# Attention and gated feed-forward on eight cores: the opening rebuilt around early fp32 scores

## The chip, the cores and the metric

The program runs on 8 cores of one Trainium2 chip; each core computes one batch element of 8, with 512 positions of 256 features, and no core talks to another. The time is that of the slowest core, in microseconds (us). Before the change it is 237.08 us, the median of 3 runs (236.79 to 237.42).

## The reference, cut to what matters

```
x = x + attn(layernorm(x))          # 32 heads of 8 dims, S = 512
  q, k, v = x @ wq.T, x @ wk.T, x @ wv.T      (split into heads)
  scores  = q . k / sqrt(8) + rel_bias[clip(j - i + 63, 0, 126)]
  ctx     = softmax(scores) @ v ;  return ctx @ wo.T
x = x + ffn(layernorm(x))
  w_hat = sign(w) * scale where |w| rounds up to scale, else 0, per group of 64
  gate, up = x @ w_hat.T ;  h = rms_norm(silu(gate) * up) ;  return h @ w_hat_p.T
```

## The kernel before, in words

The engines are TensorE (PE), VectorE (DVE), ScalarE (ACT), GpSimd (POOL) and SyncE (SP, which only issues DMAs). Every engine runs its instructions in order; all waits are semaphores written by hand.

**Units and blocks.** The 32 heads form 8 groups of 4, and 16 units of 2. A unit's scores are needed twice. First as 8 *score tiles* (2 heads x 4 query tiles, 128x512, `scores`, line 804): VectorE adds the Toeplitz bias `toep` and takes the row maximum (`maxima`, 717, instruction 727). GpSimd splits the maxima into three bf16 parts (`split_max`, 692), TensorE transposes them (`max_T`, 811), ScalarE copies them out of PSUM (`copy_max`, 748) and SP writes them by DMA into rows 120 to 122 of `q_op` (`max_in_rows`, 651). Then as 4 *score blocks* (unit, key tile): `shifted` (817, the matmul at 828) computes the transposed scores minus the maximum, `near` (833) adds the bias near the diagonal, `exponentials` (761) takes exp of 128x1024, and `values` (853) multiplies by v, once per group and key tile.

**Operands.** The scores use q and k split into three bf16 parts each, 72 rows per head, plus constant rows for the far bias. `project_qkv` (330) makes four fp32 chunks of q and k (two groups each, PSUM banks 3 to 6, line 607). ScalarE writes the first part (`head`, 565), VectorE the two others (542 to 546), SP sends the parts to DRAM (`parts_to_dram`, 395), and `load_queries` and `load_keys` (245, 256; three DMAs each) bring them back in the row order of `q_op` and `k_op`, which hold four groups (slots). The constant rows are VectorE copies of 64x2048 (`static`, 486), two for each slot. All four chunks, the v projection (`project_v`, 842) and the copies run ahead of the first score; block (0,0) waits for all of them.

**Order.** `tensor_order` (88) writes TensorE's program out: score tiles run ahead of the blocks by the table `AHEAD`. Score tiles, transposes and the sums of the weight steps share three PSUM banks in rotation (`rotation`, 66); each turn waits until the turn three before it has been read. `MAX_AT` says ahead of which tile of the next unit a unit's transpose stands: 3 for the first two, then 6. ScalarE's program follows the same list (`magnitudes` of weight step b ahead of what follows at tile (2 + b, 3), 290). So an early wait of ScalarE holds its later copies and exponentials.

**Weight steps.** The ternary weights are made in 12 steps of 128x512 beside attention: ScalarE takes |w| and sign (295, 296), TensorE the group sums (300), VectorE the scale and a comparison (307, 312), GpSimd four products after the unit's split (317 to 324, the last one increments `hat_ready`). |w| and sign have two buffers, so:

```
if b >= 2:
    act.wait_ge(hat_ready, b - 1)
```

GpSimd does step b after unit 3 + b, and issues the loads of raw weights (`load_raw`, 384) after the splits of units 1 to 6.

After the last block come the output projection, the second layer norm and the feed-forward layer, which the change leaves as they are.

Of the kernel before, what the change touches and what calls it, by code (L numbers as in the profile page):

```python
# [5 lines left out]
BF16 = mybir.dt.bfloat16  # L6
# [38 lines left out]
RAWS = STEPS // RAW_STEPS  # L45
LN_EPS = 1e-5
# [8 lines left out]
MAX_AT = (3, 3) + (6,) * (NP - 2)  # L55
# [32 lines left out]
def tensor_order():  # L88
# [77 lines left out]

def place(u, s):
# [4 lines left out]
def build(nc, x, wqk_t, wv_t, wo_t, rel_x, w_gu, w_p, eyes, fixed, out):  # L172
    with ExitStack() as ctx:
# [9 lines left out]
        d["wqk"] = sb("wqk", [P, C, 2 * D])  # L183
        d["x_sb"] = sb("x_sb", [P, T, D])
# [17 lines left out]
        for name in ("near_ready", "ids_ready", "parts_ready", "bias_ready", "v_copied", "key_rows_set", "far_rows_set",  # L202
                     "zeros_set", "dve_own", "v_w_in", "ones_set", "pool_own", "wo_in", "ext_read"):
# [7 lines left out]
        projections = project_qkv(nc, d, sb, sem, x, wqk_t, wv_t, wo_t, rel_x, w_gu, w_p, eyes, fixed)  # L211
        for name in ("sync_later", "load_raw", "load_wo"):
# [54 lines left out]
def quantisation(nc, d, sb, sem):  # L267
# [3 lines left out]
    w_abs = sb("w_abs", [P, 2, WB], BF16)  # L271
    w_sgn = sb("w_sgn", [P, 2, WB], BF16)
# [37 lines left out]
    def over_half(dve, b):  # L310
        dve.wait_ge(scale_ready, b + 1)
        nc.vector.scalar_tensor_tensor(out=w_over[:, b % 2], in0=w_scale[:, b % 2], scalar=0.5 + 2.0 ** -9,  # L312
                                       in1=w_abs[:, b % 2], op0=ALU.mult, op1=ALU.is_lt).then_inc(over_ready, 1)
# [16 lines left out]
def project_qkv(nc, d, sb, sem, x, wqk_t, wv_t, wo_t, rel_x, w_gu, w_p, eyes, fixed):  # L330
# [31 lines left out]
    qk_w_in = sem("qk_w_in")  # L362
    fixed_in = sem("fixed_in")
# [906 lines left out]
```

## Time and profile before

The profiled execution took 237.19 us; the span of its slowest core, from first to last instruction, is 235.3 us.

| stage | us from the span's start | what runs |
|---|---|---|
| opening | 0 to 30.6 | layer norm, projections, operands to DRAM and back |
| units 0 to 3 | 30.6 to 59.0 | first scores and blocks |
| units 4 to 14 | 59.0 to 161.6 | scores, blocks and 12 weight steps |
| rest of attention | 161.6 to 191.6 | unit 15, then blocks alone |
| output and feed-forward | 191.6 to 235.3 | |

A unit is said to end when GpSimd starts its split (line 697). "PEclk" is the granted clock of TensorE: 1.00 is 2.4 GHz, 0.50 is 1.2 GHz.

### The profile page before, as it was taken

The numbers are of one execution on the slowest core, as the hardware profiler recorded it, in microseconds if no ns is written. First come the engines' busy times: TensorE is split into PE (matmuls) and PEld (weight loads), VectorE is DVE, ScalarE is ACT, GpSimd is POOL, SyncE is SP. The second block draws the span as 40 slices with busy tenths as digits, with TensorE's granted clock in tenths as the row PEclk, the third lists the DMA queues.
The fourth block names the chain that finished last, engine by engine and source line by source line (L and its number), as shares of the span: only waits on it lengthen the run. The fifth ranks groups of instructions, "written<-read, shape, count | busy, mean of one in ns | idle before, by whom it ended". The sixth has DMA issues, their size and how long they took to land.

```text
span 235.3 us, 3864 instructions; the slowest of 8 cores (231.0 to 235.3 us)
## 1 busy us (share of the span) xinstructions
PE 193.4 (82%) x1345; PEld 77.8 (33%) x1356; DVE 153.2 (65%) x400; ACT 106.5 (45%) x171; POOL 97.5 (41%) x162
## 2 busy tenths in 40 slices
PE   2689668969759959785997987989699978899993
PEld 0454411212212212221222222222122225788882
DVE  1867799775965674794886996898820088922321
ACT  2032300163274353536656567575447871453340
POOL 3431001220893646488366676586500002432432
PEclk9999775556995695999799999999859999999998
DMA  5712520572220522042032022010100200000101
GB/s 117 142 15 72 167 97 26 178 239 75 89 94 18 147 94 79 15 144 72 0 105 68 0 94 78 1 56 16 46 26 0 71 0 0 0 3 1 46 3 45
DMA packets 8209, 14.94 MB, mean 64 GB/s; under 512 B 1428, under 2 KB 4605, under 8 KB 8189
## 3 DMA queue, kind: packets, MB, share of 16 engines
q1 hardware_dynamic: 6445, 10.37, 14.9%
q0 software_dynamic: 944, 3.41, 4.7%
q10 hardware_dynamic: 800, 0.91, 1.5%
q8 instruction: 11, 0.18, 0.3%
q14 instruction: 9, 0.07, 0.1%
HBM read 10.65 MB, written 3.93 MB: 62 GB/s over the span
## 4 chain that ended last, share of the span: by engine, by line
PE 43%; POOL 17%; DVE 16%; ACT 8%; DMA 8%; issue 6%; ACTq 1%; POOLq 0%; DVEq 0%
PE ps L828 10%; DVE ps L727 8%; PE ps L858 7%; PE ps L808 6%; PE ps L1159 6%; PE ps L1172 5%; ACT probs L768 4%; DMA q_op<-max_rows 4%; PE ps L837 4%; POOL w_dif L318 3%; POOL w_dif L323 3%; POOL w_dif L317 3%; POOL w_guT L324 3%; DMA eyes<-in_eyes 3%; PE ps L595 2%
## 5 line engine op out<-in xcount | busy, mean ns | idle before, releaser
L727 DVE CUSTOM_DVE_ANT_0 ps<-ps,toep 128x512 f32<-128x512 f32 x128 | 85.9, 712 | 31.1 <-PE ps L808 30.6
L768 ACT ACTIVATE probs<-ps 128x1024 f32<-128x1024 f32 x64 | 64.6, 1017 | 28.3 <-PE ps L837 27.9
L808 PE MATMUL ps<-k_op,q_op 72*128 72x512 bf16 x128 | 55.2, 449 | 3.8 <-DVE row_max L727 2.0
L828 PE MATMUL ps<-q_op,k_op 123*128 123x512 bf16 x128 | 44.4, 433 | 11.2 <-ACT probs L768 8.6
L858 PE MATMUL ps<-probs,v_st 128*16 128x512 f32 x256 | 39.2, 679 | 0.4 <-ACT probs L768 0.4
L697 POOL CAST max_parts<-row_max 128x8 bf16<-128x8 f32 x16 | 3.0, 189 | 68.2 <-DVE row_max L727 68.2
L808 PEld LDWEIGHTS ps<-k_op,q_op 72*128 72x128 bf16 x128 | 12.7, 103 | 52.0 <-DVE row_max L727 29.2
L295 ACT ACTIVATE w_abs<-w_raw 128x512 bf16<-128x512 f32 x12 | 7.5, 629 | 38.6 <-POOL w_guT L324 27.6
L837 PE MATMUL ps<-near_t,hot 96*32 96x160 bf16 (+2 forms) x512 | 22.3, 250 | 0.9 <-issue 0.7
L828 PEld LDWEIGHTS ps<-q_op,k_op 123*128 123x128 bf16 x128 | 10.0, 102 | 27.7 <-ACT probs L768 15.4
L727 DVE DVE_READ_ACCUMULATOR2_ANT row_max<- 128x1 f32 x128 | 17.9, 140 | 0.0
L989 DVE RECIPROCAL sums_T<-sums_T 96x128 f32<-96x128 f32 (+1 forms) x5 | 7.1, 1424 | 16.1 <-DMA sums_T<-ctx_scr 16.1
L837 PEld LDWEIGHTS ps<-near_t,hot 96*32 96x32 bf16 x512 | 8.0, 97 | 28.9 <-issue 28.9
L1159 PE MATMUL ps<-xnT,w_guT 128*128 128x256 f16 x128 | 16.4, 273 | 0.7 <-ACT xnT L1082 0.7
L1031 DVE TENSOR_TENSOR probs<-probs,ps 128x256 f32<-128x256 f32 x16 | 6.7, 420 | 15.3 <-PE ps L1159 13.7
L1172 PE MATMUL ps<-w_pT,probs 128*128 128x256 f32 x64 | 16.7, 383 | 0.0
L958 POOL TENSOR_TENSOR rstd<-var_eps,consts 128x1 f32<-128x1 f32 x4 | 2.4, 607 | 31.4 <-DVE var_eps L1010 31.4
L323 POOL TENSOR_TENSOR w_dif<-w_dif,w_over 128x512 bf16<-128x512 bf16 x12 | 14.8, 1234 | 0.9
L318 POOL TENSOR_TENSOR w_dif<-w_abs,w_dif 128x512 bf16<-128x512 bf16 x12 | 14.5, 1209 | 0.9
L977 POOL TENSOR_TENSOR probs<-probs 128x256 f32<-128x256 f32 x12 | 8.7, 724 | 13.1 <-ACT probs L1100 13.1
L317 POOL TENSOR_TENSOR w_dif<-w_scale,w_abs 128x512 bf16<-128x512 bf16 x12 | 13.9, 1160 | 0.1
L312 DVE SCALAR_TENSOR_TENSOR w_over<-w_scale,w_abs 128x512 bf16<-128x512 bf16 x12 | 13.8, 1152 | 0.0
(110 smaller groups left out, 210.8 us busy)
## 6 DMA issues: line engine op xcount, KB each, us to landing
q_op<-parts_scr SPq DMA_DIRECT2D x24, 96.0 KB
w_raw<-in_w_gu POOLq DMA_DIRECT2D x4, 512.0 KB, 5.2
k_op<-parts_scr SPq DMA_DIRECT2D x21, 96.0 KB
ctx_scr<-ctx_sb SPq DMA_DIRECT2D x7, 256.0 KB, 2.0
parts_scr<-split SPq DMA_DIRECT2D x3, 384.0 KB, 5.2
w_raw<-in_w_p POOLq DMA_DIRECT2D x2, 512.0 KB, 5.4
wqk<-in_wqk_t SPq DMA_DIRECT2D x1, 512.0 KB, 7.4
out<-probs SPq DMA_DIRECT2D x4, 128.0 KB, 1.9
```

The lines of the kernel that those rows point to most:

```text
L312: nc.vector.scalar_tensor_tensor(out=w_over[:, b % 2], in0=w_scale[:, b % 2], scalar=0.5 + 2.0 ** -9, in1=w_abs[:, b % 2], op0=ALU.mult, o ...
L317: chain.link(nc.gpsimd.tensor_tensor(w_dif[:], w_scale[:, b % 2], w_abs[:, b % 2], ALU.subtract))
L318: chain.link(nc.gpsimd.tensor_tensor(w_dif[:], w_abs[:, b % 2], w_dif[:], ALU.add))
L323: chain.link(nc.gpsimd.tensor_tensor(w_dif[:], w_dif[:], w_over[:, b % 2], ALU.mult))
L727: nc.vector.tensor_tensor_reduce(out=ps[:, bank, :], in0=ps[:, bank, :], in1=toep[:, P * qt:P * qt + S][:, ::-1], scale=1.0, scalar=-3.0e3 ...
L768: nc.scalar.activation(probs[:, kt % 2, 2 * pair:2 * pair + 2, :], ps[:, bank:bank + 2, :], ACT.Exp).then_inc(exp_done, 1)
L808: nc.tensor.matmul(ps[:, bank_of("tile", u, i), :], q_op[0:QK_ROWS, head, P * qt:P * qt + P], k_op[0:QK_ROWS, head, :], start=True, stop=T ...
L828: last = nc.tensor.matmul(ps[:, SHIFT_BANK + 2 * pair + s, :], k_op[0:ALL_ROWS, head, P * kt:P * kt + P], q_op[0:ALL_ROWS, head, :], start ...
L837: last = nc.tensor.matmul(ps[32 * j:32 * j + 32, SHIFT_BANK + 2 * (u % 2) + s, lo:hi], hot[:], near_t[:, off:off + hi - lo], start=False, ...
L858: last = nc.tensor.matmul(ps[32 * h:32 * h + VW, CTX_BANK, :], v_st[:, kt, GH * g + h, :], probs[:, kt % 2, h, :], start=(kt == 0), stop=( ...
L1159: last = nc.tensor.matmul(ps[:, banks[n % 2], 0:HALF_S], w_guT[:, i % C, first:first + P], x_T[:, i, cols], start=(i == 0), stop=(i == 2 * ...
L1172: last = nc.tensor.matmul(ps[:, DOWN[half][v], 0:D], hidden_T[n % 3][:, P * v:P * v + P], w_pT[:, j, :], start=(j == 0), stop=(j == NF - 1 ...
```

## The change

- A new small load `w0` holds the q and k weights of group 0, each head at a multiple of 32 rows. TensorE projects q and k of the first four heads in fp32 (`qk0`), and the 16 score tiles of units 0 and 1 multiply `qk0` directly: fp32, 8 rows, one row group of 32 a head.
- Only chunk 0 is projected ahead of the scores. Chunk 1 follows two tiles; chunks 2 and 3 become turns of the rotation at (3,4) and (5,4), with `head` on ScalarE and `parts_of` on VectorE at the same place. Chunk 1's parts and the memset of the context bank follow unit 1's maxima.
- The value projections stand between the first score tiles, two tiles to a bank.
- `MAX_AT` becomes 2 for unit 0 and 6 for all others, unit 1 too.
- x is loaded by SP alone, and the Toeplitz round trip and wv by ScalarE. `load_keys` of groups 0 and 1 are issued by ScalarE after value copies 1 and 3. SP issues unit 0's and unit 1's max rows, then chunk 1's parts and group 2's queries; group 2's keys after unit 2's max rows; group 3's queries and keys after unit 3's.
- The constant rows of slots 2 and 3 move to GpSimd; VectorE's copies for slots 0 and 1 stand behind the statistics.
- The warm-up matmuls of TensorE run on a zeroed bf16 tile at four places (2, 10, 2, 2).
- |w| and sign have three buffers.

```diff
+MAG_BUFS = 3
-MAX_AT = (3, 3) + (6,) * (NP - 2)
+MAX_AT = (2,) + (6,) * (NP - 1)
+CHUNK_AT = {(3, 4): 2, (5, 4): 3}
...
+            if (u, i) in CHUNK_AT:
+                turns.append(("chunk", CHUNK_AT[u, i], 0))
...
-    for t in range(T):
+    tiles(2)
+    order.append(("chunk", 1, 0))
+    tiles(4)
+    for t in range(0, T // 2):
         order.append(("project_v", t, 0))
+    tiles(6)
+    for t in range(T // 2, T):
+        order.append(("project_v", t, 0))
+    tiles(16)
...
+CHUNK_BANKS = {0: 3, 1: CTX_BANK}
+FIRST_BANKS = (4, 5)
+V_BANKS = (6, 5)
...
     def magnitudes(act, b):
-        if b >= 2:
-            act.wait_ge(hat_ready, b - 1)
+        if b >= MAG_BUFS:
+            act.wait_ge(hat_ready, b - MAG_BUFS + 1)
...
     def sync(sp):
         load_x(sp, 0)
-        sp.dma_start(fixed_sb[STATIC], fixed).then_inc(fixed_in, 16)
+        load_x(sp, 1)
+        sp.dma_start(d["w0"][:], w0_t.rearrange("(c p) n -> p c n", p=P)).then_inc(first_w_in, 16)
         sp.dma_start(d["wqk"][:], wqk_t.rearrange("(c p) n -> p c n", p=P)).then_inc(qk_w_in, 16)
-        sp.wait_ge(ext_ready, 1)
-        sp.dma_start(ext_scr, ext[:]).then_inc(ext_out, 16)
...
     def sync_later(sp, part):
         if part == 0:
-            sp.wait_ge(d["far_rows_set"], 4)
+            sp.wait_ge(d["parts_ready"], 2)
+            parts_to_dram(sp, 2, 2)
+            sp.wait_ge(d["static_set"], 4)
             sp.wait_ge(parts_out[2], 16)
             load_queries(sp, d, 2)
+        elif part == 1:
             load_keys(sp, d, 2)
-        else:
+        elif part == 2:
             load_queries(sp, d, 3)
             load_keys(sp, d, 3)
-            sp.wait_ge(d["parts_ready"], 4)
-            parts_to_dram(sp, 4, 2)
-            parts_to_dram(sp, 6, 2)
+        else:
+            sp.wait_ge(d["parts_ready"], part)
+            parts_to_dram(sp, 2 * part - 2, 2)
...
+    def last_static(pool):
+        pool.wait_ge(d["maxp_ready"], 1)
+        copy_rows(nc.gpsimd, q_op, far_row, 3).then_inc(d["static_set"], 1)
...
+    def parts_of(dve, chain, a):
+        dve.wait_ge(head_part, a + 1)
...
+        dve.wait_ge(first_done, 2)
+        nc.vector.tensor_copy(d["qk0"][:, 1, :], ps[:, FIRST_BANKS[1], :]).then_inc(d["qk0_ready"], 1)
+        parts_of(dve, chain, 0)
...
     def scalar(act):
         act.dma_start(rel_sb[:], rel_x).then_inc(rel_in, 16)
-        load_x(act, 1)
         act.dma_start(d["eyes"][:], eyes).then_inc(eyes_in, 16)
...
+        act.wait_ge(ext_out, 16)
+        act.dma_start(toep[:, SIDE:SIDE + SKEW], bass.AP(ext_scr.tensor, 0, [[1, P], [1, SKEW]])).then_inc(toep_in, 16)
+        act.dma_start(near_f[:], bass.AP(ext_scr.tensor, NEAR0, [[0, PARTS], [1, 32], [1, NEAR]])).then_inc(near_in, 16)
+        act.dma_start(d["wv"][:], wv_t.rearrange("(c p) n -> p c n", p=P)).then_inc(d["v_w_in"], 16)
...
+        pe.wait_ge(first_w_in, 16)
+        for n in range(2):
+            project(pe, d["w0"][:, :, P * n:P * n + P], FIRST_BANKS[n]).then_inc(first_done, 1)
         pe.wait_ge(qk_w_in, 16)
+        project_chunk(pe, 0)
...
         max_in_rows(0)
+        max_in_rows(1)
         d["sync_later"](sp, 0)
-        max_in_rows(1)
-        d["sync_later"](sp, 1)
         for g in range(NG):
+            if g in (1, 3):
+                d["sync_later"](sp, 3 + g // 2)
...
                 max_in_rows(2 * g + 2)
+            if g == 0:
+                d["sync_later"](sp, 1)
...
                 max_in_rows(2 * g + 3)
+            if g == 0:
+                d["sync_later"](sp, 2)
...
             elif kind == "project_v":
                 copy_v(n)
+                if n in (1, 3):
+                    act.wait_ge(d["parts_out"][n // 2], 16)
+                    load_keys(act, d, n // 2)
...
         def scores(u, i):
             qt, head = i // 2, place(u, i % 2)
+            if u < 2:
+                rows = slice(32 * head, 32 * head + HD)
+                nc.tensor.matmul(ps[:, bank_of("tile", u, i), :], d["qk0"][rows, 0, P * qt:P * qt + P],
+                                 d["qk0"][rows, 1, :], start=True, stop=True).then_inc(s_done, 1)
+                return
...
         def project_v(t, _):
-            if t >= 2:
-                pe.wait_ge(d["v_copied"], t - 1)
+            if t % 2:
+                pe.wait_ge(d["v_copied"], t)
```

## Rows read from the trace of the kernel before

**Rows 1.** The page: busy time of each engine, chain by engine.
```profile
PE 193.4 (82%) x1345; PEld 77.8 (33%) x1356; DVE 153.2 (65%) x400; ACT 106.5 (45%) x171; POOL 97.5 (41%) x162
...
PE 43%; POOL 17%; DVE 16%; ACT 8%; DMA 8%; issue 6%; ACTq 1%; POOLq 0%; DVEq 0%
```
**Rows 2.** Waits of ScalarE: who waited for whom, us in total, times, longest.
```profile
ACT w_abs L295 <- POOL w_guT L324: 27.6, 7, 5.2
ACT w_abs L295 <- POOL w_pT L324: 5.7, 2, 3.5
```
**Rows 3.** Timeline of the opening: start, duration, engine, line, tiles, count.
```profile
8.00 0.36 SPq L414 DMA_DIRECT2D toep<-ext_scr  x1
8.40 0.83 SPq L415 DMA_DIRECT2D near_f<-ext_scr  x1
...
13.49 0.59 ACT L563 COPY xnT<-ps 128x512 f32<-128x512 f32 x1 [0.28 <-PE ps L600]
14.22 7.10 PE L607 MATMUL ps<-xnT,wqk 128*128 128x512 f32 x16 [0.77 <-ACT xnT L563]
16.21 0.69 ACT L569 ACTIVATE split<-ps,gains 128x512 bf16<-128x512 f32 x1 [2.14 <-PE ps L607]
18.18 0.69 DVE L546 TENSOR_TENSOR split<-rest,split 128x512 bf16<-128x512 f32 x1
21.16 1.89 PE L849 MATMUL ps<-wv,xnT 128*128 128x256 f32 x8
30.56 0.64 DVE L727 CUSTOM_DVE_ANT_0 ps<-ps,toep 128x512 f32<-128x512 f32 x1
```
**Rows 4.** DMA issues by line: size and median time from issue to landing.
```profile
x_sb<-in_x SPq DMA_DIRECT2D x1, 256.0 KB, 3.4
x_sb<-in_x ACTq DMA_DIRECT2D x1, 256.0 KB, 4.3
```
**Rows 5.** Timeline around unit 1's end and unit 4's first score.
```profile
37.67 0.81 SPq L654 DMA_DIRECT2D q_op<-max_rows  x1
39.80 1.06 PE L828 MATMUL ps<-q_op,k_op 123*128 123x512 bf16 x2
41.35 0.19 POOL L697 CAST max_parts<-row_max 128x8 bf16<-128x8 f32 x1 [4.41 <-DVE row_max L727]
43.06 0.24 ACT L752 CAST max_rows<-ps 24x128 bf16<-24x128 f32 x1
48.56 0.63 ACT L295 ACTIVATE w_abs<-w_raw 128x512 bf16<-128x512 f32 x1 [5.26 <-DMA w_raw<-in_w_gu]
48.59 1.03 PE L828 MATMUL ps<-q_op,k_op 123*128 123x512 bf16 x2 [1.15 <-DMA q_op<-max_rows]
57.04 0.77 SPq L654 DMA_DIRECT2D q_op<-max_rows  x1
58.16 0.39 PE L808 MATMUL ps<-k_op,q_op 72*128 72x512 bf16 x1
```
**Rows 6.** By stage: PE, PEld, DVE, ACT, POOL, PEclk, DMA, GB/s.
```profile
59.00:161.62 102.62, 85.29 (x687) 24.16 (x697) 78.33 (x199) 55.50 (x78) 65.83 (x93) 0.90 0.21 67
144.48:161.62 17.14, 15.54 (x142) 4.71 (x145) 14.35 (x37) 11.25 (x16) 11.35 (x16) 1.00 0.10 33
153.67:161.62 7.95, 7.36 (x74) 2.24 (x74) 7.21 (x19) 4.85 (x7) 5.68 (x8) 1.00 0.16 53
```
**Rows 7.** Timeline: single operations that price new ones.
```profile
60.68 1.16 POOL L317 TENSOR_TENSOR w_dif<-w_scale,w_abs 128x512 bf16<-128x512 bf16 x1
61.50 0.89 DVE L312 SCALAR_TENSOR_TENSOR w_over<-w_scale,w_abs 128x512 bf16<-128x512 bf16 x1
70.32 1.38 DVE L312 SCALAR_TENSOR_TENSOR w_over<-w_scale,w_abs 128x512 bf16<-128x512 bf16 x1
138.02 1.03 PE L858 MATMUL ps<-probs,v_st 128*16 128x512 f32 x8
```
**Rows 8.** Busy time and clock in one stretch of the opening.
```profile
24.00:26.00 2.00, 0.32 (x1) 0.32 (x2) 1.14 (x2) 1.80 (x4) 0.00 (x0) 0.97 0.72 166
```

More of the change, by code:

```diff
@@ L210, in build @@
         quantise = quantisation(nc, d, sb, sem)
-        projections = project_qkv(nc, d, sb, sem, x, wqk_t, wv_t, wo_t, rel_x, w_gu, w_p, eyes, fixed)
-        for name in ("sync_later", "load_raw", "load_wo"):
+        projections = project_qkv(nc, d, sb, sem, x, w0_t, wqk_t, wv_t, wo_t, rel_x, w_gu, w_p, eyes, fixed)
+        for name in ("project_chunk", "head", "parts_of", "last_static", "sync_later", "load_raw", "load_wo"):
             d[name] = projections[name]
@@ new lines, in vector, with head @@
+        for slot in range(2):
+            copy_rows(nc.vector, k_op, key_row, slot).then_inc(d["key_rows_set"], 1)
+        for slot in range(2):
+            copy_rows(nc.vector, q_op, far_row, slot).then_inc(d["far_rows_set"], 1)
+        dve.wait_ge(first_done, 2)
+        nc.vector.tensor_copy(d["qk0"][:, 1, :], ps[:, FIRST_BANKS[1], :]).then_inc(d["qk0_ready"], 1)
+        parts_of(dve, chain, 0)
+    def head(act, a):
+        act.wait_ge(qk_done, a + 1)
+        if a == 0:
+            act.wait_ge(gains_set, 1)
+        nc.scalar.activation(split[:, a, 0, :], ps[:, chunk_bank(a), :], ACT.Identity, scale=gains[:, 0:1]
+                             ).then_inc(head_part, 1)
@@ L580, in scalar, with project, project_chunk, warm_up @@
         side(SIDE + SKEW, SIDE + SKEW - 1)
-        act.wait_ge(parts_out[0], 16)
-        load_keys(act, d, 0)
-        head(2)
-        head(3)
-    def tensor(pe):
+        head(act, 0)
+    def project(pe, w, bank):
+        for c in range(C):
+            last = nc.tensor.matmul(ps[:, bank, :], w[:, c, :], xnT[:, c, :], start=(c == 0), stop=(c == C - 1))
+        return last
+    def project_chunk(pe, a):
+        if a == 1:
+            pe.wait_ge(d["ends_read"], 1)
+            pe.wait_ge(ext_ready, 1)
+        project(pe, d["wqk"][:, :, P * a:P * a + P], chunk_bank(a)).then_inc(qk_done, 1)
+    def tensor(pe):
+        def warm_up(n):
+            for _ in range(WARM_UP[n]):
+                nc.tensor.matmul(ps[:, WARM_BANK, :], warm[:, 0:P], warm[:], start=True, stop=True)
+        pe.wait_ge(warm_set, 1)
+        warm_up(0)
         pe.wait_ge(rel_in, 16)
@@ L589, in tensor @@
         nc.tensor.matmul(ps[:, EXT_BANK, 0:EXT], eighths[:], rel_sb[:], start=True, stop=True).then_inc(ext_done, 1)
+        warm_up(1)
         pe.wait_ge(eyes_in, 16)
         for half in range(2):
-            pe.wait_ge(d["x_in"][half], 16)
-            for n in range(WARM_UP[half]):
-                nc.tensor.matmul(ps[:, WARM_BANK, 0:D], d["id32"], x_sb[:, T // 2 * half, :], start=True, stop=True)
             pe.wait_ge(xn_ready, half + 1)
```

167 lines of the change are left out of this document (89 added, 78 removed).

## The prediction

> **What bounds the kernel now.** I read the page first: busy shares and the chain by engine [rows 1]. No engine fills the span: TensorE has 82%, VectorE 65%, yet the chain of waits gives GpSimd 17% and DMA 8%. So the time lies in hand-offs. The waits of ScalarE name the largest one [rows 2]: it stood 27.6 + 5.7 = 33.3 us in front of `magnitudes` (line 295) until GpSimd had finished an earlier weight step, and 5.3 us once for the raw weights [rows 5]. ScalarE is in order, so exponentials and `copy_max` stand behind each of these waits. Then I read the timeline of the opening and the table by stage [rows 3, 5, 6].
>
> Two stages matter. Opening: the first row maximum runs at 30.56 [rows 3], unit 1's maxima are complete at 41.35 (GpSimd's cast), and the score block (1,0) starts at 48.59 [rows 5]. Weight stage: units 4 to 14 take 59.0 to 161.62, 102.6 us, 9.33 us a unit at a mean granted clock of 0.90 (2.4 GHz is 1.00); the last of them took 7.95 at full clock [rows 6].
>
> **Opening, part by part.** The statistics no longer follow the row copies on VectorE. The x halves took 3.4 and 4.3 us to landing [rows 4]; as SP's first two issues both are there by about 6, and the statistics and `xn` end by about 9. ScalarE now issues the Toeplitz loads and wv itself from 8.00: 0.36 + 0.83 [rows 3] and some 0.4 for wv, to 9.7. Those issues, not the transposes, become the bound of its two xnT copies (0.59 each [rows 3]): 10.9, before 14.1. Projections: 7.10 us for four chunks is 1.77 each [rows 3]; w0 twice and chunk 0 end at 10.9 + 3 x 1.77 + 0.1 = 16.3. The warm-up matmuls lie in idle time of TensorE (before, it waited on DMA there), so I cost them at nothing. `head(0)` 0.69 and the parts 1.97 (16.90 to 18.87 [rows 3]) give 19.0: the first maximum comes some 11 us earlier.
>
> TensorE then becomes the limit up to unit 1. An fp32 product of 512 columns is 7.10 / 8 = 0.89 us at full clock, where a bf16 score takes 0.39 with its drain [rows 5]. In program order: 2 scores to 18.1, chunk 1 to 19.9, 2 scores to 21.6, then four value tiles (1.89 for two [rows 3]), of which each odd one now waits about 0.4 us for ScalarE's copy of its neighbour in the same bank, and two scores between them, 28.2. Scores 0.6 and 0.7 end at 29.9, their maximum at 30.6, GpSimd's split takes 1.15 (four casts from 41.35 [rows 5]) to 31.75. The new place of the transpose, ahead of score (1,2), makes TensorE wait for that. Six more scores and the last maximum: 38.0 with scores one behind the other. If scores in separate row groups overlap, VectorE's 0.65 a tile (30.56 + 0.55 to the next [rows 3]) sets them: 35.5. Nothing in the trace shows two row groups; the nearest row is `values`, four heads in separate column groups, 8 records in 1.03 us [rows 7], which one behind the other would need 3.5, so groups can overlap. The other end is 40.8: GpSimd's new copies of 64x2048, which no row shows on GpSimd, cost between VectorE's 0.7 and 4.6 (four times 1.16, GpSimd's 512-column operation [rows 7]), and VectorE's four row copies could stand 2.8 us behind them. I take 37.5, near the serial end. GpSimd's start on unit 1 moves from 41.35 to 37.5.
>
> The Trainium skill, SBUF — State Buffer, "Who interferes with whom", says GpSimd and a VectorE copy in a two-port mode lock each other out for a whole instruction. The trace agrees that they disturb: `over_half` took 0.89 once and 1.38 beside GpSimd [rows 7]. By that rule alone the first maximum would come up to 4.6 us later and unit 1 at 40.8.
>
> Against this gain stands a moved step. Before, the transpose of unit 1's maxima (`max`, 1) stood ahead of score (2,3); ScalarE made `copy_max(1)` at 43.06 and only then waited for the raw weights. Now it stands ahead of (2,6), so ScalarE meets `magnitudes(0)` first, and both the copy and everything behind it (max rows by DMA, score block (1,0), its exponential) wait for the weight load, which GpSimd still issues after unit 1's split. From GpSimd's start on unit 1: 7.2 us to `magnitudes` (41.35 to 48.56), 1.05 for the pair, 0.24 for the copy, 2.1 for the rows (37.67 to 39.80) = 10.6; before 7.2 [rows 5]. Block (1,0): 37.5 + 10.7 = 48.2, before 48.6. **Opening: -0.4** (bounds -2.4 and +2.9): 11 us of earlier maxima shrink to almost nothing.
>
> **What moves into the stage behind.** Chunks 2 and 3 now lie in the score rotation at (3,4) and (5,4). Each adds 1.77 on TensorE (3.5 at half clock), 0.69 on ScalarE and 1.97 on VectorE; the next maximum waits behind all three. Least: VectorE's 1.97; most, at half clock, 6.2. I take 3 for chunk 2, which meets the half clock of 40 to 56, and 2 for chunk 3: **+5**. Chunk 1's parts and the memset lie behind unit 1, where VectorE waits for block (1,0) anyway: nothing. SP: `load_keys` of group 2 now comes behind unit 2's max rows instead of at 40.69. Rows issued at 57.04, then 0.77 + 2.04 of issue and 2.1 to landing make 62.0, where unit 4's first score ran at 58.16 [rows 5]: **+3.8** (0 if other work is later still, 6.9 with the 5.2 us landing of the rows issued at 43.33). Queries and keys of group 3 follow unit 3's rows, a unit ahead of need: nothing. GpSimd's last static copy sits between two splits 7 us apart: nothing.
>
> **Third magnitude buffer.** `magnitudes(b)` stands in unit 2 + b and before needed the weight step b - 2, which GpSimd does only after unit 1 + b, about 6 us into the same unit. Now it needs step b - 3, a unit older, so the 33.3 us of ScalarE waits go. Next late is VectorE: it was busy 14.35 of 17.14 us over two units, so 7.17 a unit is its floor; unit 14, with no such wait in it, took 7.95 [rows 6]. The waits also left TensorE idle and the clock at 1.2 GHz afterwards: 0.90 over the stage against 1.00 in the last units. I take 7.8, near unit 14: 11 x (9.33 - 7.8) = **-16.8** (bounds: 7.17 gives -23.7; 8.57, the pace of 144.48 to 161.62, gives -8.3). The tail has no edit: 0.
>
> **Sum:** -0.4 + 5 + 3.8 - 16.8 = -8.4. The profiled execution took 237.19 (span 235.3 and 1.9 around it), the runs' median 237.08: 228.8.
>
> **Rivals.**
> (B) The stage falls to VectorE's floor and the late keys are hidden: -0.4 + 3.9 (the two chunks on VectorE alone) - 23.7 = -20.2, 217. For: GpSimd's 5.7 and ScalarE's 4.9 us a unit are well below 7.2. Against: even unit 14 left VectorE waiting for scores.
> (C) ScalarE's waits were cover for TensorE: the two units from 144.48, with GpSimd ahead of `magnitudes` in them as everywhere, ran at full clock and at 8.57 each [rows 6]. Then -0.4 + 8.8 - 8.3 = 0.1: 237.3, no change. Against: unit 14 in the same stretch took 7.95, and the stage's mean of 9.33 lies well above.
> (D) Slower: the opening's fp32 work meets 1.2 GHz. Place: from the w0 projection to unit 1. All at twice the time of [rows 3]: three chunks 10.6, chunk 1 3.5, values 7.6, sixteen scores at 1.77 in overlapping pairs 14.2, waits 2: 10.9 + 37.9 = 48.8, block (1,0) at 59.5, +10.9; with 8.8 and -16.8 it is 240.1. It decides from GpSimd starting unit 1 after 45.9. Against: the clock fell only where TensorE was busy 0.32 us in 24 to 26 [rows 8]; the new opening has no such gap until after block (0,1). For: many scores wait for a bank.
>
> The Trainium skill, TensorEngine Tiling (Array Packing), "Key Properties", says tiles in different groups run matmuls in parallel but that a change of tiling mode drains the array. No run here shows a drain; by its parallel half alone unit 1 would be at 35.5, by its drains alone past 38.0.
>
> **How the numbers follow.** Chances: forecast 0.50, B 0.23, C 0.15, D 0.12. The forecast's own range is 224 to 234. To hold 8 in 10 it reaches to most of B and all of C: 217.5 to 238. Faster by over 0.3% (what a measurement of this kernel can tell) takes the forecast, B and a third of C, 0.78; within 0.3%, 0.04; slower, D and two fifths of C, 0.18.
>
> **What would show it.** First maximum near 19 to 21; GpSimd on unit 1 near 37.5; ScalarE waiting for the raw weights ahead of `copy_max(1)`; block (1,0) near 48; a wait for group 2's keys in front of unit 4's first score; no ScalarE wait on GpSimd ahead of `magnitudes`; units 6 to 14 at 7.2 to 8.0 us and full clock. It is wrong if units stay above 8.5 us, or if unit 1 ends after 45.9.

## The result, and the profile after

The changed kernel takes **243.36 us**, the median of 4 runs (242.79 to 243.84); the kernel before took 236.94 beside it (236.32 to 237.42). The ratio is 1.028, 95% interval 1.023 to 1.032: it is slower by 6.4 us, where 228.8 was forecast, and above the range of 217.5 to 238. The profiled execution took 243.34, with a span of 241.5 on core 5. The experiments ran on four other chips, where the kernel before had medians of 241.5, 240.3, 240.3 and 237.2, so a ratio to the kernel before on the same chip stands beside each time. A time is the median of all runs, while the ratios go over undisturbed runs alone, those in which no die is over 1% longer than the other at a lower clock and which lie within 1.5% of the fastest.

The page of after, busy time and chain by engine, answers [rows 1]:
```profile
PE 206.1 (85%) x1386; PEld 82.2 (34%) x1386; DVE 155.7 (64%) x398; ACT 109.6 (45%) x172; POOL 107.4 (44%) x166
...
PE 58%; DVE 21%; ACT 7%; DMA 6%; issue 3%; POOL 1%; SPq 1%; POOLq 0%; DVEq 0%; ACTq 0%
```
GpSimd has left the chain (17% to 1%), so the hand-off that the third buffer was for is gone; TensorE's share rose from 43% to 58%, and its busy time by 12.7 us. At full clock the added work would be some 6 us: two projections of w0 (3.70 for both) and 16 scores at about 0.53 instead of 0.39 (an estimate from the durations below). The rest goes with the lower clock: from 14 to 80 us TensorE is at 1.2 GHz for 51 us on core 5, and for 37 on the slowest core before.

Span and mean granted clock of four cores after:
```profile
core 2: 231.5 us, clock 0.910
core 3: 230.7 us, clock 0.914
...
core 5: 241.5 us, clock 0.870
core 6: 241.1 us, clock 0.870
```
There are two kinds of cores. Six runs of this kernel are on record with the spans of all cores, and each has two or three cores at a clock of 0.88 or less, now on one die, now on both; the slowest core is one of them each time.

A ledger by GpSimd's start on each unit, slowest core of both profiled executions, against what was forecast. In brackets are the times of before and after; the other numbers are after less before:

| stage | forecast | measured | missed by |
|---|---|---|---|
| to unit 1's start (41.35; 50.16) | -3.9 | +8.8 | 12.7 |
| unit 1 to unit 3 (17.65; 22.48) | +6.5 | +4.8 | -1.7 |
| unit 3 to unit 4 (6.8; 13.1) | +3.8 | +6.3 | 2.5 |
| unit 4 to unit 14 (95.8; 82.0) | -14.8 | -13.8 | 1.0 |
| behind it (73.7; 73.8) | 0 | +0.1 | 0.1 |
| sum | -8.4 | +6.2 | 14.6 |

The opening of after on core 5, in order of time (start, duration, engine, line, tiles, count, idle time before), where [rows 3] showed before:
```profile
10.71 0.59 ACT L606 COPY xnT<-ps 128x512 f32<-128x512 f32 x1 [5.60 <-PE ps L648]
...
11.23 3.86 POOL L508 COPY k_op<-key_row 64x2048 bf16<-64x2048 bf16 x2
...
11.32 1.81 DVE L562 TENSOR_TENSOR end_part<-end_rest,end_part 64x2 bf16<-64x2 f32 x1
...
13.17 0.16 DVE L564 TENSOR_TENSOR end_cols<-end_part,fixed_sb 64x6 f32<-64x6 bf16 x1
13.36 1.74 DVE L566 TENSOR_TENSOR end_all<-end_cols 64x2 f32<-64x2 f32 x1
...
15.68 1.88 PE L622 MATMUL ps<-xnT,wqk 128*128 128x512 f32 x4
...
19.28 0.69 DVE L580 COPY qk<-ps 128x512 f32<-128x512 f32 x1
...
20.12 1.13 PE L873 MATMUL ps<-qk 8*128 8x512 f32 x4 [2.56 <-DVE qk L580]
...
21.18 3.14 PE L622 MATMUL ps<-xnT,wqk 128*128 128x512 f32 x4
...
21.92 0.69 DVE L783 CUSTOM_DVE_ANT_0 ps<-ps,toep 128x512 f32<-128x512 f32 x1
```
Chunk 0 ends at 17.6, with 16.3 expected, and the first maximum starts at 21.92, with 19 to 21 expected. But VectorE reaches the copy of k into `qk0` only at 19.28: two of its operations on two columns took 1.81 and 1.74 us while GpSimd copied 64x2048, and four row copies stood ahead. TensorE waits 2.56 us, and chunk 1 takes 3.14 us instead of 1.88. The stretches of time show the clock beside it (PE, PEld, DVE, ACT, POOL busy, PEclk, DMA, GB/s), core 5 and then, below the dots, core 2:
```profile
20.00:22.00 2.00, 1.88 (x6) 0.81 (x7) 1.93 (x4) 0.00 (x0) 1.70 (x6) 0.96 0.00 0
22.00:24.00 2.00, 2.00 (x3) 0.33 (x1) 1.32 (x5) 0.00 (x0) 1.89 (x3) 0.50 0.27 66
...
28.00:32.00 4.00, 3.16 (x12) 1.17 (x12) 1.88 (x5) 0.37 (x1) 0.27 (x2) 1.00 0.49 179
...
36.00:40.00 4.00, 4.00 (x8) 1.55 (x8) 2.94 (x9) 0.00 (x0) 0.00 (x0) 0.50 0.02 4
```
Core 5 goes to 0.50 at 21.8, core 2 only at 32.8. They work at 1.2 GHz until 66 and 56.7. The wait is not the whole reason. TensorE of core 1 is idle in 18 to 20 as well, and core 1 stays at 1.00 until 33:
```profile
18.00:20.00 2.00, 0.00 (x0) 0.00 (x0) 1.97 (x3) 0.42 (x1) 1.79 (x4) 1.00 0.00 0
```
Cores 0 and 4 are late in another way. There GpSimd's copies meet the four tiles of `xn`, which take 4.59 us instead of 1.38, and unit 0 starts at 35.6 and 35.1 without an early fall of the clock. Core 0:
```profile
7.94 4.59 DVE L552 TENSOR_SCALAR xn<-x_sb,mean_var,rstd 128x256 f32<-128x256 f32 x4
8.48 3.90 POOL L508 COPY k_op<-key_row 64x2048 bf16<-64x2048 bf16 x2
```

Units 1 to 3 after, core 5, answering [rows 5]:
```profile
41.05 0.19 POOL L749 CAST max_parts<-row_max 128x8 bf16<-128x8 f32 x1 [17.10 <-DVE row_max L783]
...
42.54 6.70 PE L873 MATMUL ps<-qk 8*128 8x512 f32 x12
...
50.16 0.19 POOL L749 CAST max_parts<-row_max 128x8 bf16<-128x8 f32 x1 [6.15 <-DVE row_max L783]
...
56.59 0.63 ACT L317 ACTIVATE w_abs<-w_raw 128x512 bf16<-128x512 f32 x1 [4.08 <-DMA w_raw<-in_w_gu]
...
57.65 0.24 ACT L810 CAST max_rows<-ps 24x128 bf16<-24x128 f32 x1
...
59.88 1.03 PE L900 MATMUL ps<-q_op,k_op 123*128 123x512 bf16 x2 [1.33 <-DMA q_op<-max_rows]
```
Unit 1 starts 9.1 us after unit 0, on core 2 9.0 (31.6 to 40.6), where before it was 5.4. Its last six scores, two records each, take 6.70 us, 1.12 a score. `copy_max` of unit 1 then stands behind the raw weights as forecast, and block (1,0) comes 9.7 us behind unit 1's start (10.7 forecast), at 59.88 instead of 48.59 [rows 5].

The wait for group 2's keys, of TensorE (who waited for whom, us in total, times, longest), and the stages of units 5 to 14 and of the last two of them:
```profile
PE ps L878 <- DMA k_op<-parts_scr: 3.8, 1, 3.8
```
```profile
85.70:167.70 82.00, 73.86 (x656) 22.18 (x649) 73.28 (x184) 54.28 (x73) 60.04 (x85) 0.99 0.30 94
151.80:167.70 15.90, 14.44 (x135) 4.35 (x134) 14.65 (x37) 10.22 (x13) 11.35 (x17) 1.00 0.09 31
```
Against [rows 6] the stage runs at a clock of 0.99 and at 8.2 us a unit, where units 5 to 14 took 9.58 before (9.33 with unit 4, at 0.90); the last ones take 7.95 each. The saving is there; the units ahead of it take more than it gives.

### The profile page after: what moved, and what is told of

Its sections match the earlier page's. It is cut to its first block, busy times and chain, and to the rows that moved or that the text cites. A ratio compares the mean times of both kernels' runs of the same rounds, so it can differ in the third digit from the quotient of the medians.

```text
span 241.5 us, 3940 instructions; the slowest of 8 cores (230.7 to 241.5 us)
## 1 busy us (share of the span) xinstructions
PE 206.1 (85%) x1386; PEld 82.2 (34%) x1386; DVE 155.7 (64%) x398; ACT 109.6 (45%) x172; POOL 107.4 (44%) x166
## 4 chain that ended last, share of the span: by engine, by line
PE 58%; DVE 21%; ACT 7%; DMA 6%; issue 3%; POOL 1%; SPq 1%; POOLq 0%; DVEq 0%; ACTq 0%
PE ps L931 10%; PE ps L900 9%; DVE ps L783 7%; PE ps L878 7%; PE ps L873 7%; PE ps L1234 6%; PE ps L1247 5%; PE ps L909 4%; PE ps L922 3%; PE ps L622 3%; DVE w_over L334 3%; ACT probs L826 3%; DMA x_sb<-in_x 3%; DMA w_raw<-in_w_gu 2%; PE ps L883 1%
## 5 line engine op out<-in xcount | busy, mean ns | idle before, releaser
L878 PE MATMUL ps<-k_op,q_op 72*128 72x512 bf16 x112 | 45.6, 418 | 5.6 <-DMA k_op<-parts_scr 3.8
L900 PE MATMUL ps<-q_op,k_op 123*128 123x512 bf16 x128 | 42.7, 418 | 2.8 <-ACT probs L826 1.5
L931 PE MATMUL ps<-probs,v_st 128*16 128x512 f32 x256 | 36.4, 635 | 0.4 <-ACT probs L826 0.4
L878 PEld LDWEIGHTS ps<-k_op,q_op 72*128 72x128 bf16 x112 | 10.8, 99 | 45.9 <-DVE row_max L783 25.6
L909 PE MATMUL ps<-near_t,hot 96*32 96x160 bf16 (+2 forms) x512 | 21.8, 243 | 0.0
L873 PE MATMUL ps<-qk 8*128 8x512 f32 x32 | 16.1, 1063 | 3.4 <-DVE qk L580 2.6
L900 PEld LDWEIGHTS ps<-q_op,k_op 123*128 123x128 bf16 x128 | 10.5, 100 | 19.9 <-ACT probs L826 7.0
L345 POOL TENSOR_TENSOR w_dif<-w_dif,w_over 128x512 bf16<-128x512 bf16 x12 | 16.6, 1384 | 0.9
L1052 POOL TENSOR_TENSOR probs<-probs 128x256 f32<-128x256 f32 x12 | 8.7, 725 | 13.1 <-ACT probs L1175 13.1
```

The costliest lines, as they stand in the source:

```text
L345: chain.link(nc.gpsimd.tensor_tensor(w_dif[:], w_dif[:], w_over[:, b % 2], ALU.mult))
L873: nc.tensor.matmul(ps[:, bank_of("tile", u, i), :], d["qk0"][rows, 0, P * qt:P * qt + P], d["qk0"][rows, 1, :], start=True, stop=True).the ...
L878: nc.tensor.matmul(ps[:, bank_of("tile", u, i), :], q_op[0:QK_ROWS, head, P * qt:P * qt + P], k_op[0:QK_ROWS, head, :], start=True, stop=T ...
L900: last = nc.tensor.matmul(ps[:, SHIFT_BANK + 2 * pair + s, :], k_op[0:ALL_ROWS, head, P * kt:P * kt + P], q_op[0:ALL_ROWS, head, :], start ...
L909: last = nc.tensor.matmul(ps[32 * j:32 * j + 32, SHIFT_BANK + 2 * (u % 2) + s, lo:hi], hot[:], near_t[:, off:off + hi - lo], start=False, ...
L931: last = nc.tensor.matmul(ps[32 * h:32 * h + VW, CTX_BANK, :], v_st[:, kt, GH * g + h, :], probs[:, kt % 2, h, :], start=(kt == 0), stop=( ...
```

## Experiments

**1. The third buffer alone, on the kernel before.**
```
+MAG_BUFS = 3
-        if b >= 2:
-            act.wait_ge(hat_ready, b - 1)
+        if b >= MAG_BUFS:
+            act.wait_ge(hat_ready, b - MAG_BUFS + 1)
```


> The kernel before with three buffers of |w| and sign, nothing else of the change. Theory: the third buffer's term of the sum is right (the kernel after ran units 4 to 14 in 82.0 us on its slowest core, before 95.8), so this is 11 to 15 us faster than before: 222 to 226. Rival (the waits of ScalarE are cover for TensorE): at most 8 us faster, 229 or more. With the theory the loss of the whole change lies in the opening and units 1 to 4 alone, some 18 us of it.

Measured: the two undisturbed runs took 221.9 and 223.8. Repeated on another chip:

> The kernel before with the third buffer once more, beside the other three on their chip: 221 to 224 in undisturbed runs if the first measurement holds; over 225 would mean that part of its lead was the chip's.

Measured: 225.6 (224.9 to 225.8 undisturbed), ratio 0.952 [0.944, 0.960]. Waits of ScalarE in front of `magnitudes`, all that is left of [rows 2]:
```profile
ACT w_abs L296 <- DMA w_raw<-in_w_gu: 4.4, 1, 4.4
```
So this half of the change gives 11 to 14 us by itself (5 to 6% by the ratios), and this kernel beats both others.

**2. The other half: the changed kernel with two buffers.**

> The changed kernel with two buffers of magnitudes as in the kernel before: the other half of the change undone. The third buffer alone took about 14 us off the kernel before. Theory 1 (the two parts are independent: the opening costs about 20 us and the buffer gives about 14): total 256 to 260, units 6 to 14 at 9 us or more. Rival (with chunks and keys late in units 3 to 5, the stage is held by something else and the buffer's gain is partly used up there): 246 to 252.

Measured: 259.05 (257.9 to 260.7), 15.7 above the changed kernel on its own chip. The waits of [rows 2] are back, with 27.6 and 5.7 there:
```profile
ACT w_abs L317 <- POOL w_guT L346: 27.1, 7, 5.2
ACT w_abs L317 <- POOL w_pT L346: 5.7, 2, 3.5
```
The two parts are independent to within some 3 us, and what is left to explain is the opening with what it moves: some 20 us.

**3. The gap behind chunk 0, and VectorE's lateness.** Three kernels: ten warm-up products behind chunk 0; GpSimd's key-row copies behind its other start-up work; the copy of k into `qk0` ahead of VectorE's row copies.
```
+WARM_UP = (2, 10, 2, 2, 10)
         project_chunk(pe, 0)
+        warm_up(4)
```


> The kernel after with ten more warm-up matmuls behind chunk 0's projection, in the 2.6 us in which TensorE waits for VectorE's copy of qk0; no computation changes. Theory (the gap in front of score (0,0) lets the clock of some cores fall to 1.2 GHz 9 us earlier than on the others, and the slowest core is one of these): no core has 0.50 between 24 and 34 us, the slowest core's GpSimd starts unit 1 at 41 to 45 and not at 50, time 235 to 238. Rival (the slow cores come from the loads or from other gaps): 242 to 244, with cores as slow as before.

Measured: 240.1 (237.8 to 242.4), ratio 1.011 [0.999, 1.023]. In the profile no core falls before 33, and GpSimd starts unit 1 at 41.3 to 45.5 and not at 50, as theory 1 said; the time is some 2 us above its range. The three latest cores, 1, 3 and 7, start unit 0 at 36.1 to 36.9, and on all three `xn` took 4.59 us or more beside GpSimd's copies.

> The kernel after with GpSimd's two copies of the constant key rows (slots 2 and 3) moved behind its near and group-ones work and behind VectorE's own row copies. Theory (GpSimd's copies of 1.9 us each lock VectorE's small operations on the end columns, two of which took 1.81 and 1.74 us in place of 0.16): the chain of end columns takes 2.6 us and not 5.9, score (0,0) starts near 17.6 and not 20.1, the gap is gone, and the time is 234 to 237, a little below the kernel with the filled gap. Rival (the small operations wait for something else): the gap and 242 to 244 stay.

Measured: 241.8 (237.5 to 243.6), ratio 0.991 [0.979, 1.003], which rests on the two lowest of ten runs. The two slow operations are at 0.16 us again, `xn` at 1.38 to 1.51 on every core, and the first score runs at 17.30 on core 2. But on this core the moved copies now meet the parts of chunk 0, whose last operation takes 2.26 us instead of 0.69. TensorE waits for the first maximum, and the clock falls at 22.6. Cores 6 and 7 fall at 23.5 with no such wait.
```profile
11.13 0.16 DVE L562 TENSOR_TENSOR end_part<-end_rest,end_part 64x2 bf16<-64x2 f32 x1
...
11.52 0.16 DVE L566 TENSOR_TENSOR end_all<-end_cols 64x2 f32<-64x2 f32 x1
...
18.31 3.92 POOL L508 COPY k_op<-key_row 64x2048 bf16<-64x2048 bf16 x2
...
20.51 2.26 DVE L519 TENSOR_TENSOR split<-rest,split 128x512 bf16<-128x512 f32 x1
...
23.50 2.07 PE L873 MATMUL ps<-qk 8*128 8x512 f32 x2 [2.10 <-DVE row_max L783]
```
```
-ROW COPIES, COPY OF k INTO qk0
+COPY OF k INTO qk0, ROW COPIES
```


> The kernel after with VectorE's copy of qk0 ahead of its four copies of constant rows instead of behind them; the lock by GpSimd stays. Theory (only the gap on TensorE matters): score (0,0) starts near 17.6, no fall of the clock before 32, 235 to 238; the first maximum comes at about the same time as now, 22. Rival (the late parts of chunk 0 and the late first maximum matter, not the gap): 242 to 244.

Measured: 244.8 (243.0 to 244.9 undisturbed), ratio 1.011 [1.001, 1.022]: a miss. On core 2 the score comes at 17.59, and TensorE has nothing to do from 21.7 to 24.1, since the row copies and chunk 0's parts now stand between it and the first maximum. All eight cores fall between 23.5 and 27.2 and stay down for 6 us or more. Core 2:
```profile
22.00:24.00 2.00, 0.00 (x0) 0.00 (x0) 2.00 (x4) 0.00 (x0) 0.95 (x3) 1.00 0.01 4
24.00:26.00 2.00, 1.92 (x5) 0.98 (x6) 1.99 (x7) 0.00 (x0) 0.00 (x0) 0.84 0.59 146
```
So the gap before the first score was only one place of it: VectorE's whole program up to the first maximum is late against TensorE's. The first two repairs together:

> The changed kernel with the ten warm-up products behind chunk 0 and GpSimd's key-row copies behind its other start-up work, nothing else. Theory 1 (the early fall of the clock on some cores costs them 6 to 8 us and is a matter of the gap behind chunk 0): unit 0 starts by 34 on all eight cores, as in the kernel with four repairs, slowest core 232 to 234, total 235 to 237. Rival (the repairs of the later steps were what evened the cores out): some cores with unit 0 behind 37, total 239 to 242.

Measured: 240.1 (235.7 to 244.5), ratio 0.999 [0.993, 1.004], which rests on the four lowest of ten runs. These four, 235.7 to 237.5, have about the time that theory 1 asked for; the profiled one, at 243.9, has seven cores with unit 0 at 31.9 to 32.6, and core 2 at 38.3. There the clock fell at 25.8 with TensorE hardly idle ahead of it; core 1, no busier in 24 to 26, kept it to 32. Core 2, then core 1:
```profile
22.00:24.00 2.00, 1.80 (x5) 0.58 (x4) 2.00 (x6) 0.69 (x1) 1.94 (x2) 1.00 0.01 4
24.00:26.00 2.00, 1.61 (x6) 0.68 (x4) 1.34 (x5) 0.30 (x1) 0.60 (x3) 0.96 0.77 197
26.00:28.00 2.00, 1.87 (x4) 1.17 (x4) 0.00 (x0) 0.07 (x1) 0.00 (x0) 0.50 0.25 61
...
24.00:26.00 2.00, 1.52 (x6) 0.98 (x8) 0.34 (x2) 0.72 (x2) 0.83 (x3) 1.00 0.14 31
26.00:28.00 2.00, 1.73 (x8) 0.68 (x4) 1.30 (x4) 0.23 (x2) 0.00 (x0) 1.00 0.41 137
```
A count over the profiled executions shows how much the gap matters. Five kernels have it as in the changed one (the changed kernel, the one with two buffers, the two of section 4 and the changed kernel with bf16 scores of section 5), and 14 of their 40 cores fall before 28 and stay down for 6 us or more. Six have it filled (the first and the last kernel of this section, and four of section 5 with all repairs), and 3 of their 48 cores do. Five of these six have the copies moved too, but filling alone gave 0 of 8, and moving the copies alone 3 of 8. So the gap makes the early fall more frequent, but it is not all of its cause; what decides it on a given core stays open.

**4. Steps that were moved.** Unit 1's transpose back ahead of score (2,3), `MAX_AT = (2, 3) + (6,) * (NP - 2)`:

> The changed kernel with unit 1's maxima transposed ahead of score (2,3) again (MAX_AT = (2, 3) and then 6), so that ScalarE meets copy_max(1) before it waits for the raw weights. Theory 1 (each moved step of the opening costs by itself, and the delays add up): in the changed kernel unit 2 starts 7.6 us after unit 1 and block (1,0) 9.2 to 9.7 us after unit 1's start; here block (1,0) should start within 4 us of unit 1's start and unit 3 starts some 3 us earlier against unit 1, total 239 to 241.5. Rival (the chain through GpSimd and the raw weights, or chunk 2, is late anyway): the block is earlier but unit 3 is where it was, total 242.5 to 244. Third (the earlier transpose takes GpSimd's split onto TensorE's path ahead of unit 2 and the gap brings the clock down): total over 244.5.

Measured: 241.5 (237.6 to 244.0), ratio 1.006 [0.997, 1.016]. Unit 3 starts 19.9 to 20.8 us after unit 1 on the eight cores instead of 22.1 to 23.3 (core 2: 40.2 to 60.7; after 40.6 to 62.9). That is about 2 us, where theory 1 had 3.

Group 2's keys with its queries:
```
             load_queries(sp, d, 2)
-        elif part == 1:
             load_keys(sp, d, 2)
```


> The changed kernel with the keys of group 2 issued together with its queries, ahead of the max rows of unit 2, instead of behind them. In the changed kernel TensorE waits 3.8 to 4.1 us for them ahead of unit 4's first score, and unit 4 starts 13 us after unit 3 where the kernel before takes 7 to 8. Theory 1: that wait goes, unit 4 starts 8.5 to 9.5 us after unit 3, total 238 to 240. Rival (the max rows of unit 2, now behind 2 us of issues on SP, and the chunk are late anyway, so the wait only changes its name): unit 4 11.5 to 13 us after unit 3, total 242 to 244.

Measured: 237.8 (235.7 to 238.6 undisturbed), ratio 0.985 [0.976, 0.994]. The wait is in the list no more, and unit 4 starts 6.8 to 7.0 us after unit 3 instead of 12.7 to 13.5: 6 us a core, the whole of theory 1 and more. In total time it is 5.5 us against the changed kernel on its own chip, and some 10 by the ratios (1.028 to 0.985).

**5. All four repairs, and from there.**

> The changed kernel with four repairs at once: ten warm-up products behind chunk 0, GpSimd's two key-row copies behind its other start-up work, unit 1's maxima transposed ahead of score (2,3), group 2's keys with its queries. Theory 1 (all four delays add, each -3 to -5): 226 to 231, unit 1 started by 36 on the slowest core, unit 5 by 75. Rival (what is left of the opening, chunks 2 and 3 inside the rotation and the fp32 scores, is the larger part): 234 to 239, so that the kernel before with three buffers (about 222) stays far ahead. If it reaches 222, the rebuilt opening has nothing wrong in itself.

Measured: 232.6 (230.0 and 232.2 undisturbed), ratio 0.964 [0.929, 0.998], between the two forecasts. Every core starts unit 0 by 34.1 and none falls early, but unit 1 starts at 41.0 to 43.0, where theory 1 had 36, and the time stays 4 to 10 us above the third buffer alone. Two prices were left to test, those of the scores and of the chunks. First scores in bf16, whose row maxima then come from rounded scores:
```
-d["qk0"] = sb("qk0", [P, 2, S])
+d["qk0"] = sb("qk0", [P, 2, S], BF16)
```


> The kernel with the four repairs, with q and k of the first two units rounded to bf16 (their row maxima then come from rounded scores). Only the price of a first score changes: an fp32 score took 1.12 us at half clock, a bf16 one 0.54 to 0.64. Theory 1 (unit 1 takes 9.0 us instead of the 5.4 of the kernel before because its fp32 scores meet the clock of 1.2 GHz): unit 1 here starts 5 to 6.5 us after unit 0, total 227 to 230 where the repaired kernel has 232.6 over its runs and 230 in the best. Rival (unit 1 is slow through the waits of VectorE and the banks, or the raw load gives the start of unit 3 anyway): 8 us or more, or earlier with the later units unchanged, total within 1 us of the repaired kernel.

Measured: 225.1 (223.0 to 225.3 undisturbed), ratio 0.948 [0.932, 0.963]. Unit 1 follows unit 0 by 5.9 to 6.1 us instead of 9.0 to 9.1. By stages from unit 0's to unit 1's start, core 6; the fp32 kernel and then, below, this one:
```profile
34.10:43.00 8.90, 8.51 (x17) 3.41 (x17) 5.66 (x17) 0.26 (x1) 2.63 (x5) 0.50 0.11 33
```
```profile
30.10:36.20 6.10, 4.47 (x11) 1.03 (x11) 5.27 (x17) 0.26 (x1) 2.65 (x6) 0.57 0.16 51
```
With fp32 scores TensorE is busy 8.51 of 8.90 us and VectorE 5.66: TensorE at 1.2 GHz is the bound. In bf16 VectorE is the busiest (5.27 of 6.10). The same edit on the changed kernel as it stands:

> The changed kernel with nothing else but q and k of the first two units rounded to bf16 (their row maxima then come from rounded scores). Theory 1 (the fp32 scores at 1.2 GHz are the largest part of the opening's loss): unit 1 starts 5.5 to 6.5 us after unit 0 on every core instead of 9.0, total 236 to 239 against 243.4. Rival (the early gap is the larger part; cheaper scores leave TensorE idler, so the clock falls early on more cores): unit 0 starts at 37 to 41 on most cores, total 240 to 244.

Measured: 234.6 (231.2 to 234.1 undisturbed), ratio 0.985 [0.978, 0.991]. One word takes 8.8 us away (10 by the ratios) and turns the verdict. Beside the third buffer it is the largest single part by the times, and level with the keys by the ratios. Seven cores start unit 1 at 36.1 to 37.9, the place forecast for fp32.

Raw weights one unit earlier, on the repaired kernel and on the kernel before with three buffers (`RAW_AFTER = {n: n ...}`):

> The kernel with the four repairs, with each load of raw weights issued one unit earlier on GpSimd (the first behind unit 0's split). In the repaired kernel ScalarE waits 2.6 us for it at 44.6 and block (1,0)'s exponential ends behind it. Theory 1 (the raw load is on the path from unit 1 to unit 3): unit 3 starts 2 to 3 us earlier against unit 1, total 229 to 231. Rival (the max rows of unit 1 and chunk 2 end later anyway): less than 1 us.

Measured: 231.1 (229.9 to 232.1 undisturbed), ratio 0.975 [0.959, 0.991]; unit 3 20.0 to 20.9 us behind unit 1, as in the repaired kernel (20.0 to 20.8). The rival holds: the raw load is not on the path there.

> The kernel before with the third buffer (about 222 in undisturbed runs) and, beside it, each load of raw weights one unit earlier. There ScalarE waited 4.3 us for the raw weights ahead of magnitudes(0) and the exponential of block (1,0) stood behind. Theory 1: unit 3 starts 3 us earlier, and the gap in which TensorE's clock fell closes a little: 218 to 221. Rival (weight traffic meets the loads of the opening, or max rows end later): 221 to 224.

Measured: 223.9 and 226.1 undisturbed, ratio 0.951 [0.924, 0.979]; no gain. Unit 2 starts 8.0 to 8.3 us behind unit 1 instead of 6.8, unit 3 about as before.

Chunks 2 and 3 moved to (2,1) and (2,5):

> The kernel with the four repairs, with chunks 2 and 3 at scores (2,1) and (2,5) instead of (3,4) and (5,4), where TensorE and VectorE wait for the first blocks. Theory 1 (their place in the stage is what costs: unit 3 starts 12.8 us and unit 5 10.6 us after the unit ahead, where the kernel before with three buffers has 10.7 and 8.0): unit 5 4 to 5 us earlier, total 227 to 229. Rival (they cost the same wherever they lie in the rotation, as VectorE and TensorE at half clock are the bound there): unit 3 later by what unit 5 gains, total 231 to 234.

Measured: 232.0 (231.4 to 232.0 undisturbed), ratio 0.978 [0.959, 0.998]. Unit 5 follows unit 4 by 8.0 us again instead of 10.6 and unit 3 follows unit 2 by 9.0 to 10.2, but unit 2 starts 15.2 to 16.5 us behind unit 1 instead of 8.0. The price goes where the chunks go; one chunk's products and ScalarE's `head` behind them, core 1:
```profile
42.87 3.62 PE L621 MATMUL ps<-xnT,wqk 128*128 128x512 f32 x4
...
46.53 0.69 ACT L586 ACTIVATE split<-ps,gains 128x512 bf16<-128x512 f32 x1 [11.18 <-PE ps L621]
```

**6. Is the gap worth anything in the kernel before?** Six fp32 products in the wait of 2.7 us ahead of value tile three, with the third buffer:

> The kernel before with the third buffer and six fp32 products in the 2.85 us in which TensorE waits ahead of the third value tile, where its clock falls. Theory 1 (the clock is worth time there too): value tiles three and four take 1.9 us instead of 3.5, units 0 and 1 start 1 to 2 us earlier, total 220 to 222 against 222 to 224. Rival (VectorE's maxima and ScalarE's wait for the raw weights set the stage, and the clock falls later anyway): within 1 us of the same kernel without the filling.

Measured: 224.2 (223.0 to 225.3), ratio 0.944 [0.936, 0.952], against 225.6 and 0.952 beside it. The value tiles take 1.99 us again instead of 3.5 and the clock holds to 30 or later on all cores, but units 0 and 1 start where they did. So something other than this stretch of TensorE sets them; VectorE is the likely one, which was not tested. The gain is some 1 us, within the intervals.

The granted clock by kernel, read from stretches of 2 us on the eight cores of each profile. A fall counts when at least 6 us at 1.2 GHz follow it; the second number is the time at 1.2 GHz from 14 to 80, in us:

| kernel | falls at | at 1.2 GHz |
|---|---|---|
| before | 27 to 33 (four cores with a shorter fall from 26 ahead of it) | 34 to 39 |
| before, three buffers | 32 to 34 (all with a shorter fall from 25 to 28 ahead of it); on the second chip 27 to 35 | 27 to 31; 31 to 38 |
| changed | 21.5 and 21.8 on two cores, others 33 to 36 | 34 to 39, the two 51 |
| four repairs | 31 to 35 | 24 to 27 |
| four repairs, bf16 | 29 to 32 | 20 to 27 |

## Why the prediction was wrong, point by point

- **Third buffer, -16.8: right in mechanism and nearly in size.** Inside the change it is worth 15.7 us in total time, alone 11 to 14; units take 7.95, forecast 7.8, at a clock of 0.99. The sum's term was 1 us too large for the change and 3 to 6 for the buffer alone. Units 5 and 6, at 11.0 us (with chunk 3) and 8.5 and still partly at 1.2 GHz, were priced like the later ones.
- **First maximum at 19 to 21: nearly right** (21.92 on core 5). Ahead of it lay a miss that did harm: VectorE's four row copies and GpSimd's copies were named with their bounds (2.8 and 4.6 us) but only as a delay of unit 1 by up to 3.3 us. The wait of TensorE that they make (2.56 us from 17.6) was not followed to the clock, nor the copies to `xn` (4.59 us instead of 1.38 on cores 0 and 4). The Trainium skill, SBUF — State Buffer, "Who interferes with whom", which the prediction weighed, says that a VectorE instruction with two inputs in SBUF contends with a GpSimd instruction that reads SBUF. The trace agrees: two such operations took 1.81 and 1.74 us beside GpSimd's 3.86 for two copies, and 0.16 once those had moved. (The prediction read the 0.89 us of `over_half` in [rows 7] as undisturbed, but GpSimd's 1.16 from 60.68 overlaps it; without GpSimd beside it the operation takes 0.69.)
- **Unit 1 at 37.5: the step that failed, 12.7 us on the slowest core.** The prediction priced the opening's fp32 work at full clock, 0.89 a score, with "no such gap until after block (0,1)". By its own steps unit 0's maxima end at 30.6 and unit 1's 6.9 us later. Core 2, whose clock falls at 32.8, has unit 0 at 31.65 and unit 1 another 9.0 us later: 1.0 and 2.1 us more, the second with the last six scores at 1.2 GHz, 1.12 us each. Core 5, at 1.2 GHz from 21.8, has 41.05 and 9.1: 10.4 and 2.2 more, since the value tiles and unit 0's scores run at half speed too (2.08 us instead of 1.13 for two scores). So some 3 us of the 12.7 are paid on every core, and the larger part on those whose clock falls early. The prediction had the clock falling because TensorE was idle in 24 to 26 [rows 8]. That is part of it (section 3), but no profiled kernel keeps 1.00 beyond 39, and on its slowest core the kernel before is at 0.50 from 33 to 56. The prediction charged chunk 2 with "the half clock of 40 to 56" and let unit 1 end just ahead of it at full clock.
- **Rival D was what happened, and it was given 0.12.** It named the place (w0 to unit 1), the mark (GpSimd on unit 1 after 45.9: 50.2) and block (1,0) at 59.5 (59.88). Its 240.1 lacks 3 us, of which the keys are 2.5. It is right in part by luck: D has the low clock from the w0 projection on, with unit 1 at 48.8. On core 5 it came only at 21.8, and unit 1 was at 50.2 all the same, so misses in D's sum cancel. What was misjudged is the chance. The metric is the slowest of eight cores, so an event that meets two or three of them in each run decides the time.
- **Scores in separate row groups overlap: forecast as open, and true at both clocks.** Two scores are four records in 1.13 us (20.12), and the next product starts 1.06 behind them: 0.53 a score; at 1.2 GHz two take 2.08. The six of 6.70 us are 12 records of about 1.06 us each, so nearly two run at a time there too, and their 1.12 us is the price of a pair at 1.2 GHz with some waiting, not of scores one behind the other. The Trainium skill, TensorEngine Tiling (Array Packing), "Key Properties", says tiles in different groups run in parallel: the trace agrees by those 1.13 us. No wait for a drain shows: the product of all 128 rows behind them starts at 21.18, before the last of them ends (21.25).
- **`copy_max` behind the raw weights, 10.7 behind unit 1: right**, 9.7 measured; putting it back gives 2 us.
- **Chunks 2 and 3, +5: right.** From the kernel with three buffers alone to the repaired one, unit 2 to 3 goes from 10.6 on core 0 (9.9 to 11.4 over the cores) to 12.0 to 12.8, and unit 4 to 5 from 8.0 to 10.6: together 4 to 4.8. On the slowest core of after the stage from unit 1 to 3 took 1.7 less than forecast.
- **Keys of group 2, +3.8: right in mechanism, mis-sized.** 6.3 by the ledger, 5.5 or more in the total (section 4). The term was set from where unit 4's first score ran before. TensorE's wait for the keys is indeed 3.8, but the whole step from unit 3 to unit 4 grows by 6.3; which wait behind the keys adds the rest was not tested. The end of 6.9 written beside it was the better one.
- **What stays open:** why some cores' clock falls ten microseconds ahead of the others at the same work. And between the repaired kernel and the third buffer alone, unit 1 starts at the same time (41.0 to 43.0 and 41.2 to 42.5), while unit 5 follows it by 37.5 to 39.2 us instead of 32.2 to 33.1: the remainder lies there, 4 to 4.8 us of it where the chunks are, and the rest was not taken apart.

## What to carry to other kernels

Before moving work, look up the granted clock of the stretch that it moves to, core by core, and price it at that clock: a stretch at 1.2 GHz in the kernel before may stay one, and removing the idle time in front of it may only shift it, here from 22 to 33. When the time is that of the slowest of eight cores, an event that hits one core in four is the forecast, not a rival. Look too for what an engine's early copies meet on each core: the same two copies of GpSimd delayed `xn` on some cores and the end columns on others. And bundle nothing with a change that pays alone: here one edit of a buffer count gives 11 to 14 us, and the rest of the change costs about 20.

## What was not expected of the hardware

TensorE's clock went to 1.2 GHz in the opening on every core of each kernel looked at, at some time between 19 and 39 us (38.6 on one core with the gap filled), and came back between 43 and 72, whether the gap was filled or not, with a few us at 2.4 GHz in between on some cores; with identical programs one core fell at 26 and its neighbour at 32 after about the same busy time in the stretch ahead (1.61 and 1.52 of 2.00 us). GpSimd's copy of 64x2048 bf16 took 1.9 to 2.2 us, VectorE's 0.65 to 0.69 alone and 0.86 with GpSimd beside it (1.71 for two). Two VectorE operations on two columns took eleven times their time (1.81 against 0.16) beside such a copy.
